# State-space stage: decays and states in eight SBUF buffers in place of four PSUM banks

**Profile.** The page is one execution under the profiler, slowest core; times in us unless marked ns, Lnnn a source line. Parts: engine busy times, 40 slices in busy tenths (PEclk is TensorE's granted clock), DMA queues, the critical chain, the costliest instruction groups (busy, mean ns, idle before and its releaser), DMA issues. The chain is left out here.

```text
span 4012.1 us, 55646 instructions
## 1 busy us (share of the span) xinstructions
PE 3266.8 (81%) x16440; PEld 1860.5 (46%) x16441; DVE 2661.5 (66%) x5097; ACT 1691.1 (42%) x3279; POOL 1380.7 (34%) x1379
## 2 busy tenths in 40 slices
PE   4877787788758979889897989976787778898885
PEld 1333333333225654444445436655456456566464
DVE  2998899899976757575674847688524866323435
ACT  3645645555514535546365555411223333222222
POOL 2777777677730020110202000053454200001453
PEclk9988998899988988979798899988899889999997
DMA  3545545454530000000000000170034688000146
GB/s 90 137 123 120 124 125 123 113 130 130 132 85 1 1 15 2 2 1 2 2 2 2 2 1 1 52 192 0 34 115 123 171 151 98 16 16 0 60 128 201
DMA packets 370275, 283.15 MB, mean 71 GB/s; under 512 B 214026, under 2 KB 290366, under 8 KB 370016
## 3 DMA queue, kind: packets, MB, share of 16 engines
q1 hardware_dynamic: 356960, 246.43, 25.6%
q0 software_dynamic: 13056, 33.65, 2.5%
HBM read 205.69 MB, written 76.16 MB: 70 GB/s over the span
## 5 line engine op out<-in xcount | busy, mean ns | idle before, releaser
L378 PE MATMUL mamba_banks<-mamba_hc,ident 128*128 128x512 f32 x1024 | 561.3, 671 | 216.6 <-DVE mamba_hc L598 152.4
L428 POOL TENSOR_TENSOR mamba_dBu<-mamba_du,mamba_bcs 128x512 f32<-128x512 f32 x512 | 642.8, 1271 | 273.7 <-DMA mamba_bcs<-mamba_bc 208.5
L551 ACT ACTIVATE mamba_banks<-mamba_delta,mamba_a_neg 128x512 f32<-128x512 f32 x512 | 352.1, 691 | 243.0 <-DVE mamba_hc L598 234.0
L378 PEld LDWEIGHTS mamba_banks<-mamba_hc,ident 128*128 128x128 f32 x1024 | 196.9, 210 | 541.3 <-DVE mamba_hc L598 306.7
L1403 DVE TENSOR_REDUCE attn_mp<-attn_banks 128x1 f32<-128x512 f32 (+3 forms) x768 | 382.0, 550 | 96.6 <-PE attn_banks L1126 53.9
L591 DVE TENSOR_TENSOR_SCAN mamba_banks<-mamba_banks,mamba_dBu 128x512 f32<-128x512 f32 x256 | 312.2, 1219 | 93.7 <-POOL mamba_dBu L428 58.5
L598 DVE TENSOR_TENSOR mamba_hc<-mamba_banks,mamba_bcs 128x512 f32<-128x512 f32 x512 | 344.0, 673 | 20.8 <-PE mamba_banks L378 20.6
L591 DVE TENSOR_TENSOR_SCAN mamba_banks<-mamba_banks,mamba_h_end,mamba_dBu 128x512 f32<-128x512 f32 x256 | 327.2, 1278 | 29.5 <-ACT mamba_banks L551 20.6
L1123 PE MATMUL attn_banks<-attn_kT,attn_qT 96*128 96x512 bf16 (+3 forms) x768 | 274.4, 374 | 10.0 <-ACT attn_kT L1292 5.0
L1311 ACT ACTIVATE attn_probs<-attn_banks 128x512 f32<-128x512 f32 (+1 forms) x384 | 182.1, 528 | 180.2 <-PE attn_banks L1142 155.8
L1139 PE MATMUL attn_banks<-attn_qT,attn_kT 98*128 98x512 bf16 (+3 forms) x768 | 248.6, 339 | 10.2 <-ACT attn_probs L1311 5.3
(11 more groups left out here) (374 smaller groups left out, 6567.0 us busy)
## 6 DMA issues: line engine op xcount, KB each, us to landing
mamba_bcs<-mamba_bc SPq DMA_DIRECT2D x256, 512.0 KB, 4.9
moe_slots_moe<-moe_pad SPq DMA_DIRECT2D x2, 9252.0 KB, 58.4
moe_xg<-moe_slots_moe SPq DMA_DIRECT2D x144, 128.5 KB, 2.1
mix_qkv<-mixA_qkv SPq DMA_DIRECT2D x8, 1536.0 KB, 5.9
mixA_y<-moe_rows SPq DMA_DIRECT2D x16, 512.0 KB, 5.8
mix_qk<-mix_qkv SPq DMA_DIRECT2D x16, 512.0 KB, 7.5
mix_v<-mix_qkv SPq DMA_DIRECT2D x16, 256.0 KB, 7.5
mix_out<-mixB_oh SPq DMA_DIRECT2D x16, 256.0 KB, 7.3
```

The source lines that it names most:

```text
L378: pe.matmul(banks[:, SUMS + k % PAIR, :], c.ident[:, :], hc[:, n % RING, :], start=(st == 0), stop=True, skip_group_check=True).then_inc(s ...
L428: pool.tensor_tensor(dBu[:, n % RING, :], du[:, v, k, :], bcs[:, i_of(n) % 4, 0, :], ALU.mult)\
L551: act.activation(banks[:, n % RING, :], delta[:, v, k, :], ACT.Exp, scale=a_neg[:, k, st:st + 1])\
```

**Starting point.**

| | before |
|---|---|
| median of 3 runs | 4017.84 us |
| the profiled execution, its own time | 4014.17 us |
| its span in the profile | 4012.1 us |
| TensorE (PE) busy in the span | 3266.8 us |
| VectorE (DVE) busy | 2661.5 us |
| ScalarE (ACT) busy | 1691.1 us |
| GpSimd (POOL) busy | 1380.7 us |
| mean granted TensorE clock | 0.905 of full speed |

**Task.**

```python
u = silu(conv(xi) + conv_b)
dt, Bm, Cm = split(u @ x_proj_w.T, [16, 32])
delta = softplus(dt @ dt_proj_w.T + dt_proj_b)
A = -exp(A_log)                                  # [512, 16]
for t in range(L):                               # each channel d, each state s
    h = exp(delta[t] * A) * h + (delta[t] * u[t]) * Bm[t]
    y[t] = sum_s(h * Cm[t])
y = (y + u * D_param) * silu(z)
out = x + y @ out_proj_w.T
```

**Patch.** Decays and states no longer lie in PSUM banks 0 to 3 but in a new SBUF tensor `states` of eight buffers of 128 x 512 float32. ScalarE writes there, VectorE scans there in place and multiplies from there, and the copy of the last column reads there. A decay may now overwrite its buffer once the tile eight before it has been multiplied by C. `dBu`, `hc` and the B/C buffers keep their rings of four; the four PSUM banks are not used any more.

```diff
--- before.py
+++ after.py
@@ -217,6 +217,7 @@
 PAD = TAPS - 1
 N = NS * CB
 RING = 4
+DEEP = 8
 PAIR = 2
 HALF_N = N // PAIR
 
@@ -257,13 +258,14 @@
         dBu = s.sb("dBu", [P, RING, GN])
         h_end = s.sb("h_end", [P, NS, CB])
         hc = s.sb("hc", [P, RING, GN])
+        states = s.sb("states", [P, DEEP, GN])
         names = ("loaded consts w_ready taps_ready a_ready z_added carry_ready xi_filled xi_copied conv_filled conv_copied u_ready "
                  "z_filled z_copied sz_ready xp_filled xd_ready bc_stored dt_filled abs_ready exp_ready ln_ready relu_ready "
                  "delta_ready du_ready bc_loaded0 bc_loaded1 bc_loaded2 bc_loaded3 dA_ready dBu_ready h_ready h_end_ready "
                  "hc_ready hc_used skip_ready yg_ready out_filled out_used")
         S = {n: s.sem(n) for n in names.split()}
 
-        START = {"z_added": 2, "bc_stored": 16, "h_ready": RING, "hc_ready": RING, "hc_used": RING,
+        START = {"z_added": 2, "bc_stored": 16, "h_ready": RING, "hc_ready": DEEP, "hc_used": RING,
                  "skip_ready": PAIR, "yg_ready": CB, "out_used": 2, "out_filled": 2, "delta_ready": CB}
 
         def sem(n):
@@ -534,7 +536,7 @@
                 def keep_end(n):
 
                     _, st, k = tile(n)
-                    act.copy(h_end[:, st, k:k + 1], banks[:, n % RING, GN - 1:GN]).then_inc(sem("h_end_ready"), 1)
+                    act.copy(h_end[:, st, k:k + 1], states[:, n % DEEP, GN - 1:GN]).then_inc(sem("h_end_ready"), 1)
 
                 def decay(g, v, n):
 
@@ -542,13 +544,13 @@
                     if n % HALF_N == 0:
                         act.wait_ge(sem("delta_ready"), g * CB + k + PAIR + START["delta_ready"])
                     act.wait_ge(sem("hc_ready"), g * N + n + 1)
-                    if v == 0 and n >= RING:
-                        keep_end(n - RING)
-                        act.wait_ge(sem("h_end_ready"), g * (N // 2) + n - RING + 1)
-                    if v == 1 and n < RING:
-                        keep_end(N + n - RING)
-                        act.wait_ge(sem("h_end_ready"), (g - 1) * (N // 2) + N + n - RING + 1)
-                    act.activation(banks[:, n % RING, :], delta[:, v, k, :], ACT.Exp, scale=a_neg[:, k, st:st + 1])\
+                    if v == 0 and n >= DEEP:
+                        keep_end(n - DEEP)
+                        act.wait_ge(sem("h_end_ready"), g * (N // 2) + n - DEEP + 1)
+                    if v == 1 and n < DEEP:
+                        keep_end(N + n - DEEP)
+                        act.wait_ge(sem("h_end_ready"), (g - 1) * (N // 2) + N + n - DEEP + 1)
+                    act.activation(states[:, n % DEEP, :], delta[:, v, k, :], ACT.Exp, scale=a_neg[:, k, st:st + 1])\
                        .then_inc(sem("dA_ready"), 1)
 
                 def group(g, v, before, after):
@@ -588,14 +590,14 @@
                     dve.wait_ge(sem("dBu_ready"), g * N + n + 1)
                     if v == 1:
                         dve.wait_ge(sem("h_end_ready"), (g - 1) * (N // 2) + n + 1)
-                    dve.tensor_tensor_scan(banks[:, n % RING, :], banks[:, n % RING, :], dBu[:, n % RING, :],
+                    dve.tensor_tensor_scan(states[:, n % DEEP, :], states[:, n % DEEP, :], dBu[:, n % RING, :],
                                            0.0 if v == 0 else h_end[:, st, k:k + 1], ALU.mult, ALU.add).then_inc(sem("h_ready"), 1)
 
                 def times_c(g, n):
                     p, st, k = tile(n)
                     dve.wait_ge(sem("h_ready"), g * N + n + 1 + START["h_ready"])
                     dve.wait_ge(sem("hc_used"), g * N + n + 1)
-                    dve.tensor_tensor(hc[:, n % RING, :], banks[:, n % RING, :], bcs[:, (p * NS + st) % 4, 1, :],
+                    dve.tensor_tensor(hc[:, n % RING, :], states[:, n % DEEP, :], bcs[:, (p * NS + st) % 4, 1, :],
                                       ALU.mult).then_inc(sem("hc_ready"), 1)
 
                 def skip(g, v, p):
```

**Effect.** Slower: a run takes 12.5% more time than it did.

The kernel after takes 4514.63 us (median of 8 runs, 4513.67 to 4523.92), the kernel before 4016.88 us over 8 runs: a ratio of 1.1245, 95% interval 1.1233 to 1.1257. The change costs 497.8 us.

A forecast was written before the change was run, and what follows sets the result against it. VectorE, taking turns with GpSimd, was to bound the state-space stage: 1479 to 1666 us in place of 1070, some 50 us of idle time staying, about 20 for the last tiles; +560 taken, 4580 us, range 4420 to 4740.

The forecast's parts named there:

- Step 1: State-space stage: VectorE sets the pace, busy for 917.7 us of the 1070 us read, GpSimd beside it for 748.7.
- Step 2: Scans and products reading two SBUF tensors collide with GpSimd, as normalisation operations did: 3.41 us beside it, 1.13 after it stopped.
- Step 3: State-space stage: VectorE's busy time plus three quarters to all of GpSimd's, roughly +480 to +670 us, +560 taken.
- the lower bound: State-space stage with three quarters of GpSimd's time: 917.7 + 561.5 = 1479 us, 409 more; roughly +480 in all.
- three quarters: Normalisation: VectorE lost some 2.28 us against some 3.03 us of GpSimd's, the share carried over to the state-space stage.
- Step 4: State-space stage: the deeper ring takes away waits of 20.6 us on ScalarE and part of 93.7, some 45 in all.
- the way to the other side: Float32 scans and products don't collide with GpSimd and the deeper ring saves some 45 us: 3975 us; chance of faster 0.08.

**Why the prediction was right.**

**The main cause.** Reading both tensors of every scan and product from SBUF makes VectorE and GpSimd take turns, and VectorE's scans and products with C stretch by most of each GpSimd operation that they meet. The change cost 497.8 us (4514.63 against 4016.88). With GpSimd's 512 products for `dBu` cut from 512 columns to 8, the changed kernel took 4027.28 us, and with all its tile-sized operations of the stage cut, 3951.83 us, with scans of 1216 and 1288 ns in place of 2131 and 2163. The Trainium skill, SBUF — State Buffer, section on SBUF's two separate sides, has the rule: a VectorE operation with two SBUF inputs and a GpSimd operation that reads SBUF lock each other out. The trace agrees in kind: scans of 2.28 us beside GpSimd and 1.27 us as soon as it had ended. That GpSimd is the other party is shown by these cuts; that it is its reads of SBUF and not its writes was not tested, as no run moved them apart.

**Step 1, VectorE sets the pace of the stage: right.** In the changed kernel it counts as busy for all of 130 us between 320 and 450 us, and its scans waited for ScalarE or for a carried state for 1.5 us in all.

**Step 2, the collision carried over from the normalisation: right, and the weakest link of the argument.** The prediction took four normalisation operations of VectorE that had been slowed beside GpSimd as evidence for scans and products with two SBUF inputs, and said that they agree with the rule on two SBUF inputs. Each of the four reads only one tensor beside its scalars per partition, so they showed a collision with GpSimd, but of another kind; that it would hold for scans and products rested on the rule. The runs then showed it. With four buffers and only the product reading two SBUF tensors (the scan reads PSUM) the kernel took 4087.55 us, with only the scan doing so 4216.94 us (one run), with both doing so 4515.22 us, and the kernel before beside them 4012.67 us, so both kinds collide. The costs don't add: 75 and 204 us apart, 503 together. As long as one of VectorE's two instructions reads PSUM, part or all of GpSimd's turn passes beside it: a tile takes 2.15 us when the scan alone collides, 2.79 when both do, 1.78 when none does.

**Step 3, the size: the right term, its share taken too high, and the lower bound partly lucky.** The sum was VectorE's busy time plus three quarters to all of GpSimd's, which gave 480 to 670 us more, and 560 was taken. Measured, scans and products grew by 594.1 us for 624 tile-sized GpSimd operations (512 products for `dBu` and 112 others) of 1.27 us each, 792 us: 594.1 / 792 = 0.75. In a single tile a GpSimd product cost a scan 2.28 - 1.27 = 1.01 us, 0.80 of its 1.27. The middle between three quarters and all of GpSimd's time added some 62 us that never came: 4580 was predicted, 4514.63 measured, inside 4420 to 4740.

That 0.75 stands on both sides is partly luck. The three quarters came from setting four slowed operations of 3.41 us against four others of 1.13 us, taken to be of the same length. The slowed ones are longer in themselves. In the kernel before, the same four at the start of the stage, with GpSimd idle until 24.60 us, show it:

```profile
23.14 1.38 DVE L192 TENSOR_SCALAR mamba_z<-x,mamba_moments,mamba_rstd 128x256 f32<-128x256 f32 x4
24.44 1.14 DVE L199 TENSOR_SCALAR mamba_xn<-mamba_z,mamba_rstd_z 128x256 f32<-128x256 f32 x4
24.60 3.33 POOL L450 TENSOR_TENSOR x<-x,mamba_z 128x512 f32<-128x512 f32 x2 [8.84 <-DVE mamba_z L192]
```

With GpSimd's operations cut away they take 1.37 us in the middle of the stage too. So they lost 3.41 - 1.38 = 2.03 us and not 2.28, against 3.03 us of GpSimd's, a share of 0.67. Put into the same sum, that gives a lower bound of some +420 us in place of +480. And the measured share is itself a mixture. Cutting GpSimd's 512 products for `dBu` brought the busy time of VectorE's scans and products with C from 1577.5 to 1057.5 us, 520.0 less, which is 0.80 of those 512 times 1.27 us (651 us). Cutting GpSimd's 112 other operations took off the last 74 us, 0.52 of their 142.

**Step 4, the gain of the deeper ring, named as the way to the other side: near in size, but not shown to be the wait that was named, and hidden.** Some 45 us had been put on it, mostly for scans that wait for ScalarE. With GpSimd's operations cut away, the kernel with eight SBUF buffers took 3951.83 us and the one with four PSUM banks 3991.26, 39.4 us apart; but of the 44.5 us less idle time there, 22.7 were ahead of scans and 21.8 ahead of products, which had waited for TensorE, and depth was not separated from place. With GpSimd at work, four SBUF buffers took 4515.22 us and eight 4514.63: a VectorE that is held up at every tile hardly ever waits for ScalarE (1.5 us in all), so nothing is left for the ring to save.

**What to carry to other kernels.**

Before an operand of a VectorE instruction goes from PSUM to SBUF, count its SBUF inputs and look at what GpSimd does beside it: the second SBUF input costs nothing alone (1216 ns against 1219) and most of a GpSimd operation when there is one (1.01 us of 1.27). Leaving one of VectorE's alternating instructions on PSUM gives GpSimd a place to work in. A place in the trace where a collision already happens can give its size, if the slowed operation is set against itself undisturbed (1.38 us here, not the 1.13 us of another operation) and if it is an operation of the kind that will collide.

**What the runs showed that was not expected.**

- The collision works in both directions, and on short operations too. With all its tile-sized operations cut, GpSimd's products of 8 columns took 732 ns on average in the changed kernel and 210 ns in the kernel before, where scans and products don't collide with them, while the changed kernel's scans stayed at 1216 ns. The short operation waits and the long one is not measurably slowed, which speaks for turns and against a rate shared by both.
- A mean hides it: the product with C has a mean of 935 ns in the changed kernel, but this line of the trace (minimum, median and maximum in ns) shows that at least half are as short as ever, and the others carry the wait:

```profile
L600 DVE TENSOR_TENSOR mamba_hc<-mamba_states,mamba_bcs x512: 656/660/1754, 93.0 to 1656.1; 128x512 f32<-128x512 f32 x171
```

- TensorE's granted clock was lower too. In the stretch from 20 to 1090 us its mean was 0.80 of full speed in the changed kernel, where TensorE was busy for 713 us, 0.91 in the kernel before, where it was busy for 838, and 0.92 in the changed kernel with GpSimd's product cut, where it was busy for 844; the mean matmul of the state sums took 832, 671 and 683 ns. There is no sign that this set the time: VectorE's products with C waited for TensorE for 0.0 us in the changed kernel.
